# Attention steps without a maximum tile take their four heads in the order 1, 0, 3, 2 in place of 1, 3, 0, 2

## What was changed

The order of the four heads becomes a function of the step. Steps with tiles keep 1, 3, 0, 2. Steps with `2 * p + LEAD >= TILES`, which are steps 244 to 255, take 1, 0, 3, 2. The scores on PE, the exponentials on ACT and the ring of banks follow the same function. `last_unit` stays head 2 in both.

```diff
-ORDER = (1, 3, 0, 2)
+ORDER = ((1, 3, 0, 2), (1, 0, 3, 2))
...
+        def order(p):
+
+            return ORDER[2 * p + LEAD >= TILES]
+
...
-            e += [("unit", STEPS * (p // STEPS) * HG + p % STEPS * HG + h) for h in ORDER[:2]]
-            e += [("unit", STEPS * (p // STEPS) * HG + p % STEPS * HG + h) for h in ORDER[2:]]
+            e += [("unit", p * HG + h) for h in order(p)]
...
-            return b_at[("unit", p * HG + ORDER[-1])]
+            return b_at[("unit", p * HG + order(p)[-1])]
...
-                scores(p, ORDER[0])
+                scores(p, order(p)[0])
...
-                exp(p, ORDER[0])
+                exp(p, order(p)[0])
```

More of the change, by code:

```diff
@@ L692, in _ @@
                     tile_first(t0)
-                scores(p, ORDER[0])
+                scores(p, order(p)[0])
                 if tiles:
                     tile_second(t0)
-                scores(p, ORDER[1])
+                scores(p, order(p)[1])
                 if p >= LAG:
@@ L700, in _ @@
                     tile_first(t0 + 1)
-                scores(p, ORDER[2])
+                scores(p, order(p)[2])
                 if tiles:
                     tile_second(t0 + 1)
-                scores(p, ORDER[3])
+                scores(p, order(p)[3])
                 if p >= LAG:
@@ L925, in _ @@
                     take_u(p // NQT - 1)
-                exp(p, ORDER[0])
-                exp(p, ORDER[1])
-                exp(p, ORDER[2])
-                exp(p, ORDER[3])
+                exp(p, order(p)[0])
+                exp(p, order(p)[1])
+                exp(p, order(p)[2])
+                exp(p, order(p)[3])
                 if p % NQT == 2 and p >= NQT:
```

## The program it belongs to

```python
qkv = x @ W_qkv.T + b_qkv
scores = jnp.einsum('bhqd,bhkd->bhqk', q, k) / math.sqrt(Hd)
bias = -slopes[:, None, None] * rel            # rel = |key position - query position|
probs = jax.nn.softmax(scores + bias[None], axis=-1)
out = jnp.einsum('bhqk,bhkd->bhqd', probs, v)
...
x = _layernorm(x + out @ W_out.T + b_out)
...
_, idx = jax.lax.top_k(xf @ centroids.T + expert_biases, 8)
x = _layernorm(x + shared(xf) + routed(xf))    # 64 experts, 128 -> 64 -> 128, silu
```

## Where the time went without the edit

| what | value |
| --- | --- |
| median of 3 runs | 1256.15 us (1253.75 to 1257.08) |
| the profiled execution's own time | 1254.81 us |
| its span in the profile | 1253.0 us |
| PE busy | 1173.8 us, 94% of the span |
| DVE, ACT, POOL busy | 1052.3, 942.1, 406.3 us |
| steps 244 to 255, first score to last exponential | 703.48 to 744.74 us |

### Its profile

One profiled execution on the slowest core, in us unless ns is written; L12 is line 12 of the kernel. 1 busy time (PEld: TensorE's weight loads), 2 busy tenths in 40 slices (PEclk: granted clock), 3 DMA queues, 4 the chain that ended last, 5 costly groups with the idle time before them and its releaser, 6 DMA issues. The chain is left out here.

```text
span 1253.0 us, 25957 instructions
## 1 busy us (share of the span) xinstructions
PE 1173.8 (94%) x8488; PEld 609.9 (49%) x8488; DVE 1052.3 (84%) x1936; ACT 942.1 (75%) x1765; POOL 406.3 (32%) x564
## 2 busy tenths in 40 slices
PE   3899999999999999999999986699999989999995
PEld 1343333333333333333333445477777756777773
DVE  2689999999999999999999658678887778887787
ACT  1468888888888888888888766566666667666665
POOL 3434223422342234423422314333333322333330
PEclk7989999999999999999999997899999999999998
DMA  8843123212331232122200000000000000100021
GB/s 201 276 153 64 36 42 61 59 31 35 61 57 38 29 62 50 28 29 52 51 8 7 2 10 7 11 26 26 26 25 22 26 16 21 26 26 26 26 54 34
DMA packets 47977, 57.73 MB, mean 46 GB/s; under 512 B 14352, under 2 KB 40848, under 8 KB 46480
## 3 DMA queue, kind: packets, MB, share of 16 engines
q1 hardware_dynamic: 47744, 56.16, 19.7%
q10 hardware_dynamic: 144, 0.39, 0.2%
HBM read 44.73 MB, written 12.85 MB: 46 GB/s over the span
## 5 line engine op out<-in xcount | busy, mean ns | idle before, releaser
L1060 DVE CUSTOM_DVE_ANT_0 junk<-ring_a,corr_add_sb 128x1024 bf16<-128x1024 f32 x512 | 620.6, 1220 | 64.5 <-PE ring_a L566 55.6
L908 ACT ACTIVATE probs<-ring_c 128x512 f32<-128x512 f32 x1024 | 556.9, 598 | 85.2 <-PE ring_c L622 66.5
L566 PE MATMUL ring_a<-k_stack,q_stack 56*128 56x512 f32 x1024 | 370.5, 446 | 18.7 <-DMA k_stack<-x 15.0
L622 PE MATMUL ring_c<-q_stack,k_stack 58*128 58x512 f32 x1024 | 374.7, 445 | 0.1
L662 PE MATMUL ring_c<-probs,v_stage 128*32 128x256 f32 x4096 | 327.4, 392 | 6.7 <-ACT u_sb L893 5.8
L994 ACT ACTIVATE hid<-ring_c 128x512 f32<-128x512 f32 x264 | 158.3, 600 | 131.2 <-PE ring_c L784 131.2
L566 PEld LDWEIGHTS ring_a<-k_stack,q_stack 56*128 56x128 f32 x1024 | 150.3, 186 | 212.4 <-DVE row_max L1060 124.9
L1212 DVE TENSOR_TENSOR hid_w<-ring_c,hid 128x512 f32<-128x512 f32 x256 | 177.0, 691 | 87.3 <-ACT hid L994 83.1
L1340 POOL TENSOR_TENSOR probs<-probs,corr_mul_sb 128x512 f32<-128x512 f32 x128 | 164.4, 1284 | 187.0 <-ACT probs L908 185.1
L1217 DVE TENSOR_TENSOR hid_lo<-hid_w,hid_hi 128x512 fp32r<-128x512 f32 x264 | 182.5, 692 | 0.1
L662 PEld LDWEIGHTS ring_c<-probs,v_stage 128*32 128x32 f32 x4096 | 81.0, 108 | 190.9 <-issue 138.6
(11 more groups left out here) (132 smaller groups left out, 867.7 us busy)
## 6 DMA issues: line engine op xcount, KB each, us to landing
k_stack<-k_bias SPq DMA_DIRECT2D x32, 256.0 KB
w_raw<-in_w_pairs SPq DMA_DIRECT2D x64, 128.0 KB, 2.0
k_stack<-k_parts SPq DMA_DIRECT2D x90, 64.0 KB
q_stack<-q_parts SPq DMA_DIRECT2D x90, 64.0 KB
corr_add_sb<-in_corr_add SPq DMA_DIRECT2D x32, 128.0 KB, 3.5
attn<-in_x_t SPq DMA_DIRECT2D x4, 512.0 KB, 12.2
q_parts<-x SPq DMA_DIRECT2D x4, 512.0 KB, 11.7
k_parts<-x SPq DMA_DIRECT2D x4, 512.0 KB, 9.2
```

Of the source, the lines that this page charges most:

```text
L566: return nc.tensor.matmul(ring_a[:, t % 2, 512 * half:512 * half + 512], q_stack[r:r + ROWS_A, g % 3, h // 2, 128 * qt:128 * qt + 128], k_ ...
L622: nc.tensor.matmul(psum, k_stack[r:r + ROWS_B, i % 3, h // 2, 128 * kt:128 * kt + 128], q_stack[r:r + ROWS_B, i % 3, h // 2, 512 * qh:512 ...
L908: nc.scalar.activation(probs[:, p % NP_SLOTS, h, :], ring_c[:, entry % 3, :], ACT.Exp).then_inc(b_free, 1)
L1060: nc.vector.tensor_tensor_reduce(out=junk[:, t % 2, :], in0=ring_a[:, t % 2, :], in1=corr_add[:, h, 896 - 128 * qt:896 - 128 * qt + S], sc ...
```

## A guess before measuring

PE was taken to bound the bare steps, with ACT done earlier in each; gains of 3.2 - 0.02 + 0.17 + 0.19 = 3.5 us took the median from 1256.15 to 1252.65 us, overall range 1249.3 to 1256.2.

## Measured

Run time stayed within half a per cent, down by 0.24%.

| what | before | after |
| --- | --- | --- |
| median of 22 runs | 1256.89 us (1253.00 to 1260.28) | 1254.25 us (1251.85 to 1258.10) |
| ratio, 95% interval | | 0.9976 (0.9967 to 0.9985) |
| span of the profiled execution | 1253.0 us | 1254.4 us |
| bare stretch: first score of step 244 to the end of the last exponential | 41.26 us | 38.72 us |

The kernel got faster by 0.24%, 3.0 us, with an interval of 1.9 to 4.1 us. The forecast was 3.5 us. The median of after, 1254.25, lies 1.6 above the forecast of 1252.65; 0.7 of that comes from the kernel before, whose median was 1256.15 in 3 runs and is 1256.89 in 22. The profiled execution of after has a longer span than that of before, though; so the stretches have to be read one by one.

A forecast was written before the change was run, and what follows sets the result against it.

The forecast's parts named there:

- PE bounds the bare steps, and the change makes pairs run together: Bare steps: PE sets the pace; a pair's two score matmuls, in different row halves, start at the same hundredth.
- A pair across the halves costs 0.33: Score pairs on PE in bare steps: two matmuls in opposite halves take 0.33 us, against 0.66 before.
- The fourth unit is held by the bank until 1.24: Bare step, three-bank ring: unit 4 waits for ACT to free unit 1's bank, starting at 1.24, not 0.90.
- A step gains 0.32: Bare steps 244 to 252 and 254: each 0.32 us shorter, 3.61 for 3.93 or 2.14 for 2.46.
- "At" 6 gets a wait of 0.15 for POOL: Step 253: 0.36 of cover becomes a wait for POOL's scaling, 0.15 with handing over, so the step gains 0.17.
- The last step gains 0.19 up to its last exponential: Step 255: ACT runs four units back to back, reaching the last exponential's end at 2.66 against 2.85.
- The sum: All twelve bare steps: 3.2 - 0.02 + 0.17 + 0.19 = 3.5 us gained.
- Nothing is lost behind: Behind the attention: the whole shift is kept at no loss; the table load of 1.28 covers the difference.
- The rival of the clock: Stretch behind attention: the granted clock rises earlier or later, plus or minus 1.7 us; chance 0.12, half to either side.
- The rule on weight loads: Score pairs: loads overlap only matmuls of another row group, so alternating could win up to 0.63 per pair, not 0.33.

The follow-up runs named there:

- old_5banks: The kernel before, head order 1, 3, 0, 2 in all steps, with five ring banks instead of three from step 244 on; ratio 1.0002 to before.
- same_half_tiles: The kernel before with head order 0, 2, 1, 3 in all steps, so tiles stand beside scores of their own row half; 2136.95 us.
- alt_5banks: The changed kernel with five ring banks instead of three from step 244 on; ratio 0.998 to before.
- old_5banks_grouped: Order of before (1, 3, 0, 2), five banks, and in bare steps all four score matmuls together, then both p_t_v parts; ratio 0.9957 to before.

## Review

### Why the prediction was right, and which term was off

- **PE bounds the bare steps, and the change makes pairs run together.** Right: the matmuls of the first pair start together, and the stretch got shorter at a clock of 1.00. old_5banks shows that the banks by themselves aren't it.
- **A pair across the halves costs 0.33.** Wrong. I took half of the 0.66 that two consecutive pairs take in the earlier trace rows as the cost of one. A pair alone costs 0.42 to 0.44, and a second behind it 0.22; the rows of two pairs can't be halved. The 0.1 too little per pair showed twice in the step: unit 3 at 1.01 in place of 0.90, and `p_t_v` 0.42 behind unit 4 in place of 0.33. Only the second made the step longer; the first was swallowed by the hold of unit 4, which was luck. Where the 0.22 come from that a run of scores pays once can be read in part. A first matmul, whose weight load has no cover, takes 0.49 in the rows and one behind it in the same half 0.39 (and step 0 of same_half_tiles). And a covered score is followed 0.32 later where `p_t_v` comes next (717.39 to 717.71), but 0.23 later where another score of its half does (74.29 to 74.52). So about 0.1 falls on the start of a run and about 0.1 on the change to `p_t_v`. What in that change costs it stays open.
- **The fourth unit is held by the bank until 1.24.** Right: 1.25 in after, and with five banks it starts with the third. Its price was 0.25 a step and not 0.34, as unit 3 came later. ACT was not named as what ended the wait, as I had said it would be.
- **A step gains 0.32.** The mis-sized term: it measured 0.21 (3.93 to 3.72, and 2.46 to 2.25 for the plain step 252), because `p_t_v` came 0.42 behind unit 4. Steps 244 and 245 together gained 0.35 where the sum has 0.62: there the maximum transpose also came 0.67 behind the second `p_t_v` in place of 0.57, with ACT named as what ended the wait. The first eleven steps together gained 2.3 and not 3.3.
- **"At" 6 gets a wait of 0.15 for POOL.** Hardly seen in after, where "at" 6 comes 0.61 behind `p_t_v` in place of 0.57: with steps that gain 0.21, the cover nearly holds. With alt_5banks, whose steps gain 0.47, it is 0.48.
- **The last step gains 0.19 up to its last exponential.** Right, 2.65 against 2.85.
- **The sum.** 2.5 us in the stretch and not 3.5, so the sum was too large by 1.0. The interval of the time (1.9 to 4.1) holds both, so it is no support for the 0.32 a step that the 3.0 lies near the forecast.
- **Nothing is lost behind.** Nothing speaks against it: norm and router took 49.7 against 50.6, and the rest 458.3 against 457.7, differences as large as those between executions. The rival of the clock is real in size: in this execution the first expert matmuls ran at half clock to about 801.8, where before they did to about 798.7.
- **The rule on weight loads** that I set against the earlier trace rows is not what the sum missed: by it the gain would have been larger than forecast, and it was smaller. But the Trainium skill, "TensorE: Matmul & The Clock Gate", says in the same section, on packing small matmuls, that matmuls start and end strictly in program order. The trace of old_5banks_grouped shows one that did not start in that order (715.95 against 716.28), and the measurement decides.

Over the profiles, what varies between executions could be seen: the first score came at 67.5 to 73.2 us, norm and router took 49.7 to 51.2, the rest 457.3 to 458.3. Together these ranges are about as large as the spread of 6 to 8 us in the runs of one kernel.

### What to carry to other kernels

When the trace shows two pieces together, don't halve them to price one: ask what each run of like instructions pays once. Before making producers faster, follow the ring they write into; here the fourth unit of three banks took back half of each step's gain, and two unused banks together with grouping the four matmuls nearly tripled the gain (7.1 us against 2.5 in the stretch), while grouping without the banks lost, and the banks alone, under the order of before, changed nothing. And an alternating order matters where something else, here `p_t_v` over all rows, stands on both sides of the pair; with four in a row PE found the free half by itself, and the order of before did as well as the new one (34.2 both).

### What the runs showed of the hardware that I had not expected

- PE started a matmul of the lower row half ahead of one of the upper half that stood before it in the program (old_5banks_grouped: 715.95 against 716.28). The kernel's `b_full` counts completions and doesn't name them. If the count rises in the order of finishing, a reader that waits for "two done" may be let go by units 1 and 0 while unit 3 is under way. In these runs ACT came to its second unit 0.49 behind its first, when all four starts lay behind it. Whether the counts rise in program order was not tested.
- With one row half busy at a time and PE busy throughout, the granted clock stayed at 0.50 for 1488 us in the one execution of same_half_tiles; in the same steps with both halves busy at once (before, 78.5 to 703.48) it was 1.00. In the bare steps, where the tiles are gone and the output projection (all 128 rows) has come in, it rose again at 1595.6, while the scores still ran one half at a time. So it is not the serial scores alone that go with the low clock; what does was not tested. Busy time of the bare stretch of same_half_tiles, in two pieces:

```profile
1578.80:1595.60 16.80, 16.80 (x81) 7.45 (x77) 1.48 (x3) 6.77 (x13) 1.79 (x4) 0.50 0.01 3
1595.60:1627.50 31.90, 31.90 (x266) 16.97 (x269) 17.40 (x70) 20.38 (x39) 4.18 (x4) 1.00 0.00 1
```
